# Expert tiles begun evenly over thirteen ticks, and their outputs taken from PSUM by VectorE with the bias added

### What does this kernel compute?

```python
x = feature                                     # [32, 256, 128]
h = layernorm(x) * (1 + ca) + sa                # sa, ca, ga, sb, cb, gb from silu(c) @ wmod
# attention: a scan of 192 steps over a window of 64 rows; each new row enters the window
def step(buf, q_i):
    ki = concat([buf, zeros(B, 1, D)], axis=1)
    alpha = softmax(einsum('bwd,d->bw', q_i[:, None] * ki, w2_w) + w2_b, axis=1)
    v_i = einsum('bwd,bw->bd', ki, alpha)
    return concat([buf[:, 1:], v_i[:, None]], axis=1), v_i
x = x + ga * layernorm(tanh(v_local) * h + h)   # with gain and shift
# mixture of 8 experts, the best 2 for each token
h = layernorm(x) * (1 + cb) + sb
combine = softmax over the top 2 of (h @ router_w + router_b)
for e in range(8):
    acc += (relu(h @ W1[e] + b1[e]) @ W2[e] + b2[e]) * combine[e]
x = x + gb * acc
```

### Which lines change?

TILE_TICKS gets a fourth number: tiles are begun evenly between a first and a last tick, about ten in thirteen ticks, where they were begun in successive ticks. The two matmuls with ones that added the second bias are gone. VectorE instead of ScalarE takes a tile's output out of PSUM, and adds the bias of the tile's expert, which is now held in all partitions; for that it reads the table of experts as TensorE and ScalarE do. In step 12 the epilogue of the last block is put into fewer ticks, and its routing and tables come in ticks 10 and 13. Combining of blocks 9 to 12 moves into step 13.

```diff
 TILE_TICKS = {
-    0: ((1, 2, 10), (2, 2, 10), (3, 2, 11)),
-    1: ((4, 2, 10), (5, 2, 10), (6, 2, 11)),
-    2: ((7, 2, 10), (8, 2, 10), (9, 2, 11)),
-    3: ((10, 2, 14), (11, 2, 14), (12, 2, 3)),
-    4: ((12, 5, 16), (13, 0, 7)),
-    5: ((13, 7, 23),),
+    0: ((1, 2, 12, 10), (2, 0, 12, 10), (3, 0, 12, 11)),
+    1: ((4, 2, 12, 10), (5, 0, 12, 10), (6, 0, 12, 11)),
+    2: ((7, 2, 12, 10), (8, 0, 12, 10), (9, 0, 12, 11)),
+    3: ((10, 2, 12, 11), (11, 0, 12, 13), (12, 2, 8, 7)),
+    4: ((12, 9, 20, 12), (13, 0, 10, 11)),
+    5: ((13, 11, 33, 23),),
 }
+LATE_COMBINE = {t: (9, 2 * t) for t in range(8)}
+for _blk, _t in ((10, 19), (11, 24), (12, 29)):
+    LATE_COMBINE.update({_t + k: (_blk, 4 * k) for k in range(4)})
-    _at = [_s * TICKS + _t + _i for _s, _t, _k in _runs for _i in range(_k)]
+    _at = [_s * TICKS + _t + _i * (_z - _t + 1) // _k for _s, _t, _z, _k in _runs for _i in range(_k)]
...
-            sp.wait_ge(s_b2z, 1)
-            sp.dma_start(b2_sb[0:1, :, :], b2.rearrange("(a e) d -> a e d", a=1)).then_inc(s_router, 16)
+            sp.dma_start(b2_sb[:, :, :], b2.rearrange("(a e) d -> a e d", a=1).to_broadcast([128, E, D])
+                         ).then_inc(s_router, 16)
...
-            def tile_out(i):
-                act.wait_ge(s_y, i + 1 + SEED2)
-                if i >= RING:
-                    act.wait_ge(s_give[i % RING], 16 * (i // RING))
-                act.activation(y_out[:, i % RING, :], ps_y[:, 0:128], ACT.Copy).then_inc(s_yo, 1)
...
-                    if u - DONE in TILE_AT:
-                        tile_out(TILE_AT[u - DONE])
...
-                        if t == e_end:
+                        if t == (FINAL_ROUTE if s == FINAL else e_end):
                             top_exp(blk)
...
                 for f in range(FC):
-                    pe.matmul(ps_y[:, 0:128], hid[:, i % 2, f, :], w2_sb[:, e, f, :], start=(f == 0), stop=False)
-                pe.matmul(ps_y[:, 0:128], ones[:, :], b2_sb[:, e, :], start=False, stop=True).then_inc(s_y, 1)
+                    m = pe.matmul(ps_y[:, 0:128], hid[:, i % 2, f, :], w2_sb[:, e, f, :], start=(f == 0),
+                                  stop=(f == FC - 1))
+                m.then_inc(s_y, 1)
...
+            def tile_out(i):
+                n = TILE_CHUNK[i]
+                k = i - TILE0[n]
+                if k == 0:
+                    dve.wait_ge(s_tabs, n + 1)
+                if k % 8 == 0:
+                    at = WORD0[n] + k // 8
+                    word[0] = dve.value_load(experts[0:1, at:at + 1], min_val=0, max_val=8 ** 8 - 1)
+                e = word[0] // 8 ** (k % 8) % 8
+                dve.wait_ge(s_y, i + 1 + SEED2)
+                if i >= RING:
+                    dve.wait_ge(s_give[i % RING], 16 * (i // RING))
+                dve.tensor_tensor(y_out[:, i % RING, :], ps_y[:, 0:128], b2_sb[:, bass.ds(e, 1), :].rearrange(
+                    "p a d -> p (a d)"), ALU.add).then_inc(s_yo, 1)
...
+                t_route, t_slots = (FINAL_ROUTE, FINAL_ROUTE + 3) if s == FINAL else (STEP0 + TB, STEP0 + TB)
...
                     elif j >= 0 and blk is not None and not scan:
-                        for p in range(4):
-                            place(4 * j + p)
+                        for p in range(FINAL_PLACES if s == FINAL else 4):
+                            place((FINAL_PLACES if s == FINAL else 4) * j + p)
+                    if u - DONE in TILE_AT:
+                        tile_out(TILE_AT[u - DONE])
...
-                    if blk is not None and j == TB:
+                    if blk is not None and t == t_slots:
                         slots_of(blk)
+                        if s == FINAL:
+                            for i in range(N_TAB - 1):
+                                table(NCH - 1, i)
+                    if s is not None and s > FINAL and t in LATE_COMBINE:
+                        late, i0 = LATE_COMBINE[t]
+                        for i in range(i0, i0 + (2 if late == OWN else 4)):
+                            combine(i, late)
...
-            for i in range(N_TAB - 1):
-                table(NCH - 1, i)
             body(FINAL + 1, None, False)
-            for blk in range(OWN, NBLK):
+            for blk in range(OWN + 4, NBLK):
                 for i in range(4 * G):
                     combine(i, blk)
...
+FINAL_PLACES, FINAL_ROUTE = 12, 10
```

More of the change, by code:

```diff
@@ L357, in adaln_block_kernel @@
         s_w1c = [sem(f"s_w1c{q}") for q in range(WRING)]
-        s_b2z = sem("s_b2z")
         s_h1 = sem("s_h1")
@@ L515, in _ @@
             pool.sem_inc(s_ident, 1)
-            pool.memset(b2_sb[:, :, :], 0.0).then_inc(s_b2z, 1)
             order(pool.memset(mask[:, :, :], 0.0))
@@ L1373, in combine @@
                 m.then_inc(s_cmb, 1)
+            word = [None]
+            def tile_out(i):
[12 more added lines that the diff above has]
+                    "p a d -> p (a d)"), ALU.add).then_inc(s_yo, 1)
             def window_max(s):
@@ L1494, in body @@
                 for t in range(ticks_of(s) if s is not None else TICKS):
+                    u = s * TICKS + t if s is not None else -TICKS
                     j = t - STEP0
@@ L1513, in body @@
                         coefficients(s)
-                    if blk is not None and j == TB:
+                    if blk is not None and t == t_route:
                         route_a(blk)
```

### What does the profiler show before the change?

One profiled execution on the slowest core, in us unless ns is written; L12 is line 12 of the kernel. 1 busy time (PEld: TensorE's weight loads), 2 busy tenths in 40 slices (PEclk: granted clock), 3 DMA queues, 4 the chain that ended last, 5 costly groups with the idle time before them and its releaser, 6 DMA issues.

```text
span 973.7 us, 26300 instructions
## 1 busy us (share of the span) xinstructions
PE 681.7 (70%) x8012; PEld 605.1 (62%) x8012; DVE 662.4 (68%) x3275; ACT 395.0 (41%) x1408; POOL 398.1 (41%) x510
## 2 busy tenths in 40 slices
PE   2215422358778796969778786969889798799960
PEld 2114322257767685857767675857768697789960
DVE  5464556995877868587997868798867877514313
ACT  0314000215344362625345362625446374566640
POOL 6385135513040332533343363135046343476614
PEclk9555855668788797978789796978889798999995
DMA  9961000024242333614244452425346354577743
GB/s 167 110 149 50 1 14 31 32 70 129 59 117 81 85 102 89 171 43 138 81 127 112 110 145 46 137 66 153 94 120 181 77 152 140 164 207 223 210 127 91
DMA packets 116251, 107.10 MB, mean 110 GB/s; under 512 B 15921, under 2 KB 88561, under 8 KB 116114
## 3 DMA queue, kind: packets, MB, share of 16 engines
q1 hardware_dynamic: 104114, 84.04, 34.9%
q0 software_dynamic: 9920, 20.34, 7.1%
q10 hardware_dynamic: 2080, 1.05, 0.4%
HBM read 75.22 MB, written 27.26 MB: 105 GB/s over the span
## 4 chain that ended last, share of the span: by engine, by line
PE 53%; DVE 25%; POOL 6%; issue 5%; ACT 4%; SPq 4%; DMA 2%; ACTq 0%; POOLq 0%; DVEq 0%
PE ps_h L958 17%; PE ps_y L976 13%; PE ps_wide L911 6%; PE ps_y L977 3%; SPq L405 3%; PE ps_wide L926 3%; DVE prod L1435 2%; PE ps_wide L933 2%; PE ps_x L951 2%; PE ps_scan L891 2%; POOL x_sb L583 2%; DVE col L1442 2%; PE ps_wide L855 2%; ACT wgt L729 1%; DVE stats L1144 1%
## 5 line engine op out<-in xcount | busy, mean ns | idle before, releaser
L958 PE MATMUL ps_h<-x_T,w_cur 128*128 128x128 f32 x1360 | 201.0, 293 | 3.1 <-ACT x_T L735 2.1
L742 ACT ACTIVATE hid<-ps_h,b_sb 128x128 f32<-128x128 f32 x680 | 194.5, 372 | 8.3 <-issue 7.3
L976 PE MATMUL ps_y<-w_sb,hid 128*128 x1360 | 185.5, 280 | 15.1 <-ACT y_out L750 14.4
L958 PEld LDWEIGHTS ps_h<-x_T,w_cur 128*128 128x128 f32 x1360 | 176.1, 202 | 30.5 <-issue 18.9
L976 PEld LDWEIGHTS ps_y<-w_sb,hid 128*128 128x128 f32 x1360 | 167.7, 194 | 19.8 <-issue 19.6
L595 POOL TENSOR_TENSOR rstd<-mv,eps_t 128x4 f32<-128x4 f32 x32 | 6.4, 200 | 379.4 <-DVE mv L1150 297.6
L608 POOL DMA_INDIRECT xs_dram<-h_rows,slots x128 | 127.1, 993 | 37.7 <-issue 37.7
L729 ACT ACTIVATE wgt<-cross 128x1 f32<-128x1 f32 (+3 forms) x192 | 61.0, 318 | 150.6 <-DVE cross L1447 93.6
L1433 DVE SCALAR_TENSOR_TENSOR prod<-wgt,cross 128x1 f32<-128x1 f32 (+3 forms) x192 | 33.0, 172 | 103.7 <-ACT wgt L729 102.0
L750 ACT ACTIVATE y_out<-ps_y 128x128 f32<-128x128 f32 x170 | 47.4, 279 | 117.7 <-PE ps_y L977 115.4
L629 POOL DMA_INDIRECT yc<-y_dram,y_slots x72 | 71.7, 996 | 50.1 <-DMA out_dram<-yc 29.4
(11 more groups left out here) (220 smaller groups left out, 1297.9 us busy)
## 6 DMA issues: line engine op xcount, KB each, us to landing
w_cur<-in_L_ffn_W_dram SPq DMA_DIRECT2D x170, 256.0 KB
xg<-xs_dram SPq DMA_DIRECT2D x170, 64.0 KB
y_dram<-y_out SPq DMA_DIRECT2D x170, 64.0 KB
x_sb<-in_L_attn_feature_dram SPq DMA_DIRECT2D x32, 128.0 KB, 11.5
ring_rows<-v_rows SPq DMA_DIRECT2D x44, 64.0 KB
out_dram<-yc SPq DMA_DIRECT2D x36, 64.0 KB
w_sb<-in_L_ffn_W_dram SPq DMA_DIRECT2D x8, 256.0 KB, 4.5
xs_dram<-h_rows,slots POOLq DMA_INDIRECT x128
```

The source lines that it names most:

```text
L742: m = act.activation(hid[:, i % 2, f, :], ps_h[:, i % 2, 128 * f:128 * (f + 1)], ACT.Relu, bias=b1_sb[:, e, f:f + 1])
L958: m = pe.matmul(ps_h[:, i % 2, 128 * f:128 * (f + 1)], w1_cur[:, i % WRING, 128 * f:128 * (f + 1)], x_T[:, i % 2, :], start=True, stop=True)
L976: pe.matmul(ps_y[:, 0:128], hid[:, i % 2, f, :], w2_sb[:, e, f, :], start=(f == 0), stop=False)
```

### How long did it take before?

| | |
|---|---|
| median of 3 runs | 976.49 us (974.2 to 980.43) |
| profiled execution, its own time | 975.43 us |
| span of the profile | 973.7 us |
| PE busy | 681.7 us (70%), 8012 matmuls |
| DVE busy | 662.4 us (68%) |
| ACT busy | 395.0 us (41%) |
| POOL busy | 398.1 us (41%) |
| granted TensorE clock, mean | 0.814 |
| chain that ended last | PE 53%, DVE 25%, POOL 6%, issue 5%, ACT 4% |
| of it on the second bias (L977) | 3% |

### Did it help?

The kernel now needs 2.9% more time.

The kernel after takes 1003.99 us (median of 4 runs, 1001.17 to 1007.89), the kernel before on the same chip 975.35 us: 1.0287 times as long, 95% interval 1.0234 to 1.0339. It is 28.6 us slower, where 954.5 us was forecast.

A forecast was written before the change was run, and what follows sets the result against it. Bound by the clockwork of ticks in the twelve scan steps and by TensorE alone in the tail: 976.5 + 2 (bias load) - 22 (eleven steps) - 2 (tail) = 954.5 us, range 932 to 984 us.

The forecast's parts named there:

- VectorE's part: Scan and tail: ten new operations cost 2 us a step; routing and tables holding up outputs cost 3 us in the tail.
- The new operation on VectorE: Scan step: ten new operations at 0.35 us cost 3.5 us if all lie on the loop, taken as 2 us.
- part of it would fall into the wait for ScalarE's exponential: Scan step: VectorE's wait for the exponential hides part of the new operations' 3.5 us, leaving 2 us.
- scan steps win back 4 to 5 us of TensorE's time: Each scan step: about 3 us from ticks above VectorE's beat, and 1 to 2 us from TensorE staying busy.
- 0.9 us above VectorE's beat: Scan step: about five ticks exceed VectorE's 2.01 us beat by 0.9 us, some 4.5 us; about 3 us won back.
- TensorE would stay busy to the step's end: End of each scan step: TensorE staying busy, where its mean granted clock was read as 0.85, wins 1 to 2 us.
- the tail is TensorE's alone: Tail: TensorE busy 82.65 of 87 us, so 49 tiles losing two matmuls each save 14 us.
- four more tiles: Tail: 53 tiles begin after the scan instead of 49, at about 2.2 us each, giving back 9 us.
- The spread of the tiles: Scan steps: spreading tiles, together with dropping the ones, wins back about 3 us a step.
- The strongest way to the other side: Scan: outputs and waits for TensorE land whole on VectorE's loop, losing 2 us a step, about 995 us; slower given 0.13.
- Loading the bias into all partitions: Start: copying b2 into every partition while the inputs load adds an estimated 2 us.

### Why was the prediction wrong?

The main cause of the loss: taking the outputs out of PSUM was moved from ScalarE to VectorE, and with it the exchange of the outputs' only PSUM bank with TensorE came into the loop that the scan hangs on. The changed kernel took 1004.0 us; with ScalarE copying the outputs again, the second bias left out and all else as changed, it took 960.0 us. That is 44 us, more than the whole loss of 28.6 us. An add of the same shape on VectorE that nobody waits for brought back only 8.1 of the 44 us. The other 36 are the exchange, 27 of them in the eleven scan steps: TensorE stood there 43.0 us for VectorE to free the bank, against 20.0 us with ScalarE copying beside that idle add, and VectorE then waited 15 us more for ScalarE's exponentials, which came late behind it, and 8 us more for TensorE.

The forecast missed by about 50 us, and the exchange is the smaller part of that. All of the change but VectorE's part was to bring 47 us (44 in the scan, 5 in the tail, less 2 for loading the bias); the kernel with ScalarE copying, at 17 us less than before, shows what it brought: by its profile 16.6 us in the scan, a tail 11.7 us longer, and 10 us at the start that nobody forecast. VectorE's part was to cost 25 us (22 in the scan, 3 in the tail) and cost 44. So about 30 us are gains that did not come and 19 the price of the exchange; at the forecast price of 25 us the kernel would have taken about 985 us, slower than before as well.

Point by point:

- **The new operation on VectorE was priced as work: 2 us for each of eleven steps.** This step failed. The size of the operation was right, even high (forecast 0.35 us, measured 0.288), and as mere work about ten of them cost a scan step 0.7 us (the idle add made the eleven steps 595.4 us instead of 587.2). With the exchange they cost 3.2 us a step (622.2 us instead of 587.2). The Trainium skill's page "VectorE: DVE Perf Modes", in the section on the TRN2 errata, gives (N + 151) / 0.96 ns for an fp32 add of two tensors, checked there at 512 and 2048 columns; worked out from it, an estimate for 128 columns is 291 ns. The trace agrees with 288 ns. A right price for the instruction says nothing of what its place in the chain costs.
- **That part of it would fall into the wait for ScalarE's exponential** holds for the work, not for the exchange. With the idle add that wait fell from 80.6 to 60.6 us in the eleven steps; with VectorE taking the outputs it was 75.5 us. The circle is: VectorE takes an output after its row; only then may TensorE begin the next one; VectorE needs that one after its next row, and ScalarE's list, with the exponentials in it, is held up by TensorE meanwhile. As a mean over eleven steps rows 13 to 16 came every 2.5 us, where they were 2.0 us apart before and with ScalarE copying. In one step in which an output took TensorE 2.02 us with ScalarE copying, ScalarE waited 0.60 us for it, and the rows stayed 1.9 us apart.
- **That scan steps win back 4 to 5 us of TensorE's time** was too much, and this step weighed most. Without the matmuls with ones the kernel before gained 12.7 us in eleven steps, 1.2 us a step; with the spread as well, and ScalarE copying, 16.6 us, 1.5 us a step. The forecast took a middle tick to lie 0.9 us above VectorE's beat, and most of that to be won. Without the ones the copies of successive tiles were still 2.66 us apart in the middle of step 7, only 0.22 us less than before, and ScalarE still waited 0.95 us for each: TensorE's other matmuls go on setting the beat.

```profile
550.19 0.28 ACT L750 ACTIVATE y_out<-ps_y 128x128 f32<-128x128 f32 x1 [0.95 <-PE ps_y L976]
...
552.85 0.28 ACT L750 ACTIVATE y_out<-ps_y 128x128 f32<-128x128 f32 x1 [0.95 <-PE ps_y L976]
```

- **That TensorE would stay busy to the step's end, where its mean granted clock was 0.85,** was wrong, and misread the row: 0.85 is the mean of a whole step. Over rows 11 to 16 the clock was 1.00 before already, and it fell to 0.88 in the kernel after. One step shows its end: in the kernel before, the values matmuls that followed at once on 14 tiles' work took 1.90 us at a granted clock of 1.00; in the kernel after, 3.67 us at 0.50, after TensorE had stood 1.59 us (timelines of the two kernels, the same step):

```profile
752.02 1.90 PE L926 MATMUL ps_wide<-coef_bd,o_rows 128*128 128x64 f32 x16
```
```profile
761.36 3.67 PE L920 MATMUL ps_wide<-coef_bd,o_rows 128*128 128x64 f32 x16 [1.59 <-DVE coef_bd L1476]
```

- **That the tail is TensorE's alone, so that the ones are worth 14 us there,** was wrong though TensorE was 95% busy. Without the ones the kernel before had the same tail, 165.0 against 164.9 us: TensorE was busy 8.6 us less, and stood longer for the tiles' rows from DMA (3.2 us, 0.3 before), for ScalarE's copies of the transposed rows (4.3 us, 2.1 before) and in smaller waits. Which limit stands behind is not shown. With ScalarE copying, the changed tail took 176.6 us, 11.7 more than before; the tiles' new ticks are probably the larger part of it, for with VectorE taking the outputs the old ticks had a tail 9.6 us shorter, close to the 9 us forecast for four more tiles. VectorE's part is another 5.1 us (181.7 - 176.6), forecast at 3: in the tail TensorE stood 9.7 us for VectorE to free the bank (1.3 us for ScalarE), 4.75 of them in one wait in which VectorE made the tables.
- **The spread of the tiles** came to nothing: with the old ticks the changed kernel took 1004.0 us as well. There it saves 8.7 us in the scan and loses 9.6 in the tail. With ScalarE copying and no ones it is alike: 587.2 us instead of 591.1 in the scan, 176.6 instead of 165.0 in the tail, 960.0 instead of 957.8 in all (the epilogue's and the combining's new places are in this pair too).
- **The strongest way to the other side** was named in part: every output and its wait for TensorE landing whole on VectorE's loop, 2 us lost in each of eleven steps, 995 us. The loss was 1.7 us a step. But VectorE's own wait for outputs was 8.5 us in the eleven steps, not most of it; the rest came by TensorE's wait for VectorE and the late exponentials. The loss of 1.7 us also holds smaller gains than forecast, so that 995 us lies near for a reason that is partly luck. What this way lacked was the tail, which lost 16.8 us.
- **Loading the bias into all partitions was to cost 2 us at the start, for which no row was given.** The changed kernel's profile reached the first values matmuls 7.5 us earlier than before. The kernel without the ones, with the old load, reached them 5.2 us earlier too, so this is not the load's. Nearly all of it lies in one wait of VectorE for the feature rows from DMA: 11.6 us before, 4.7 in the changed kernel, 7.3 without the ones. Why those rows land at different times stays open, and so does the cost of the load.

Whether the exchange is dear only because TensorE falls to its lower clock was tested too. Two matmuls with zeros for each tile gave TensorE the work of before back, and its granted clock over rows 11 to 16 rose from 0.88 to 0.96; the kernel took 1020.9 us, 17 us more. The clock is not the main cause, though the lower clock of ten late outputs can have cost up to an estimated 9 us. Two banks for the outputs, which would open the circle, were not tried, nor was another place for the operation in VectorE's list.

### What carries over to other kernels?

Before moving an operation to another engine, look who waits on the two sides of its data, and not at the idle share: in this kernel the engine that carries the serial recurrence paid 36 us for exchanging a single buffer with TensorE, at 0.29 us a time, and the other engine did not. Price the wait by its circle, from one hand-over to the next, and do not read the cost off the largest wait: most of VectorE's 93.6 us lay where they cost little. A gain wants the same care: a tick that lies 0.9 us above the beat gives back only what the engine that sets it is spared, here 0.22 us. And a stretch in which TensorE is 95% busy may have its next limit just behind: take the work out once and look, before its whole time is counted as gain.

### What did the runs show of the hardware?

A shorter TensorE program was not always a less busy TensorE. With 340 matmuls fewer its busy time fell from 681.7 to 658.5 us where ScalarE kept the copies, and rose to 691.2 us in the changed kernel: there the 1360 matmuls of the outputs took 201.6 us instead of 185.5, since the eight of an output took 2.07 us in a late row of step 7, at a granted clock of 0.50 after a wait of 2.20 us, and 1.15 us in the kernel before at 1.00. The two values of the granted clock, 0.50 and 1.00, are the levels of 1.2 and 2.4 GHz, and the values matmuls of 3.67 and 1.90 us show them directly.

Two matmuls that are busy 0.28 us each in the profile were worth less when they were taken out: 0.22 us for both in the middle of step 7, and 8.6 us of TensorE's busy time over the 51 tiles of the tail, 0.17 us a tile.
